# State-space scan beside an FFN: other places for the FFN jobs in the TensorE queue and in the passes

### What is the reference?

```python
xn = _layernorm(x)
# attention: a diagonal state-space scan, 16 states for each of 1024 channels
delta = softplus(einsum('btd,ed->bte', xn, Wd) + bd)
a_pos = softplus(a_log) + 0.0001
def step(state, (x_t, dt)):
    a_bar = exp(-dt * a_pos)
    state = a_bar * state + dt * b_param * x_t
    return state, state.sum(-1)
attn = einsum('btd,ed->bte', y, Wo) + bo
# ffn
real = einsum('bti,io->bto', xn, cos(theta + theta_noise))
imag = einsum('bti,io->bto', xn, sin(phi + phi_noise))
ffn = sqrt(real * real + imag * imag)
out = x + attn + ffn
```

### What does the change do?

In the last pass the FFN jobs get the places of the middle pass: seven during the scan (blocks 0 to 4, 6 and 7) and nine in the projection stage. Their results go to the same ring of buffers as in the middle pass, and not into `xn32`. In all passes the matmuls of a job issued during the scan are no longer one run of 16 ahead of the block's scan steps, but four groups of four, each issued with a scan step, behind the entries that evacuate the last block and prepare the next one. ScalarE's and GpSimd's part of the job is issued at the end of the block.

```diff
-        ring_ap = ring_ap + [xn32[:, 512 * s:512 * s + 512] for s in range(12)]
-        ring_stt = [0] * (NRING + 12)
-        ring_g = [0] * (NRING + 12)
+        ring_stt = [0] * NRING
+        ring_g = [0] * NRING
...
+            def emit_ffn_mm_part(i, g):
+                dt_, c0, wdth = cjobs[i]
+                im = g // 2
+                half = g % 2
+                src = cos_bf if im == 0 else sin_bf
+                bank = pt[im]
+                if half == 0:
+                    wait("tensor", "S", trig_s_last[0] if dt_ < 4 else trig_h1[0])
+                    wait("tensor", "S", bfree_s.get(("pt", im), 0))
+                    wait("tensor", "V", bfree_v.get(("pt", im), 0))
+                tl = None
+                for k in range(half * 4, half * 4 + 4):
+                    tl = run("tensor", lambda e, k=k, dt=dt_, c0=c0, w=wdth, b=bank, s=src: e.matmul(
+                        b[:, 0:w],
+                        s[:, k * 1024 + dt * P:k * 1024 + (dt + 1) * P],
+                        xnbf[:, k * TP + c0:k * TP + c0 + w],
+                        start=(k == 0), stop=(k == NDT - 1)),
+                        "T" if k == NDT - 1 else None)
+                if g == 1:
+                    ffn_mm[i] = (tl, None)
+                elif g == 3:
+                    ffn_mm[i] = (ffn_mm[i][0], tl)
+                    ffn_ti[0] = tl
...
-            if p == 0:
-                ffn_at = {6: [0], 7: [1]}
-                NFC = 2
-            elif p == NPH - 1:
-                ffn_at = {dt_: [2 * dt_] for dt_ in range(NDT)}
-                NFC = nch
-            else:
-                ffn_at = {0: [0], 1: [1], 2: [2], 3: [3], 4: [4],
-                          5: [], 6: [5], 7: [6]}
-                NFC = 7
+            ffn_at = ({6: [0], 7: [1]} if p == 0
+                      else {0: [0], 1: [1], 2: [2], 3: [3], 4: [4],
+                            5: [], 6: [5], 7: [6]})
+            NFC = 2 if p == 0 else 7
...
-                for jb in ffn_at.get(dt, []):
-                    emit_ffn_mm(jb)
...
-                if p == NPH - 1:
-                    aux.append(("fch", 2 * dt, 0))
-                    aux.append(("fmm", 2 * dt + 1, 0))
-                    aux.append(("fch", 2 * dt + 1, 0))
...
+                for jb in ffn_at.get(dt, []):
+                    for g_ in range(4):
+                        aux.append(("fmg", jb, g_))
...
-                if p != NPH - 1:
-                    for jb in ffn_at.get(dt, []):
-                        emit_ffn_chain(jb)
+                for jb in ffn_at.get(dt, []):
+                    emit_ffn_chain(jb)
```

More of the change, by code:

```diff
@@ L613, in ring_avail_waits @@
             def ring_avail_waits(j, eng):
[L614 to L620, removed]
                 if j < 3:
@@ L684, in rslot @@
                 return i - NRING + 3
[L686 to L692, removed]
             def emit_ffn_chain(i):
                 dt, c0, wdth = cjobs[i]
-                j = rslot2(i)
+                j = rslot(i)
                 li = i % 2
@@ L825, in _build @@
                                 bdg_ev[adt] = ("S", ev_d)
[L826 to L829, removed]
+                        elif kind == "fmg":
+                            emit_ffn_mm_part(adt, ac)
                     if hoisted:
@@ L967, in _build @@
                 slot = it % 2
-                jr = rslot2(it)
+                jr = rslot(it)
                 wait("vector", "T", tw)
```

### What did one profiled run look like?

How to read it: one execution, slowest core, us unless ns; L and a number is a source line. 1 busy time by engine, 2 the same in 40 slices (tenths; PEclk the granted TensorE clock), 3 DMA queues, 4 the chain that set the end, 5 groups by cost and what they waited for, 6 DMA issues and landing times.

```text
span 1121.7 us, 9285 instructions; the slowest of 8 cores (1114.1 to 1121.7 us)
## 1 busy us (share of the span) xinstructions
PE 588.9 (52%) x2248; PEld 248.5 (22%) x2248; DVE 820.5 (73%) x721; ACT 578.0 (52%) x924; POOL 156.0 (14%) x127
## 2 busy tenths in 40 slices
PE   2233444344477455455545556747456546655565
PEld 1111111111133221112211124433122212221133
DVE  5189888988822559999999964344889777977843
ACT  5884866667633245556665533413565545554500
POOL 2477000000012000000000011201110011001112
PEclk9965555656678675666666668957776656665689
DMA  8877000000013200000000012312000000000024
GB/s 245 223 218 217 32 28 29 19 1 1 1 57 110 84 10 1 0 1 0 1 0 1 0 39 70 106 62 71 0 1 0 1 1 0 0 1 1 0 85 126
DMA packets 36323, 51.65 MB, mean 46 GB/s; under 512 B 3120, under 2 KB 19760, under 8 KB 36272
## 3 DMA queue, kind: packets, MB, share of 16 engines
q1 hardware_dynamic: 33584, 42.68, 13.0%
q0 software_dynamic: 2688, 8.39, 2.3%
HBM read 42.67 MB, written 8.39 MB: 46 GB/s over the span
## 4 chain that ended last, share of the span: by engine, by line
DVE 39%; PE 24%; issue 17%; ACT 15%; DMA 2%; POOL 1%; DVEq 1%; ACTq 0%; SPq 0%; POOLq 0%
DVE grot L837 32%; ACT abar L784 8%; PE pd L961 6%; PE pt L657 4%; PE pt L667 4%; PE pd L296 4%; DVE sfm L975 2%; ACT bdg_bf L177 2%; DMA xsub<-xin 2%; PE pe L377 1%; PE py L989 1%; DVE xsub L439 1%; PE py L377 1%; PE pt L377 1%; PE py L875 1%
## 5 line engine op out<-in xcount | busy, mean ns | idle before, releaser
L837 DVE TENSOR_TENSOR_SCAN grot<-abar,gcar,vbuf 128x768 bf16<-128x768 f32 (+1 forms) x380 | 654.9, 1782 | 82.3 <-ACT abar L784 68.0
L784 ACT ACTIVATE abar<-delta,nega 128x768 f32<-128x768 f32 (+1 forms) x380 | 334.0, 894 | 224.6 <-DVE grot L837 223.9
L875 PE MATMUL pe<-grot,bdg_bf 128*128 128x384 bf16 x256 | 83.3, 432 | 122.9 <-DVE grot L837 122.8
L875 PE MATMUL py<-grot,bdg_bf 128*128 128x384 bf16 x256 | 83.3, 434 | 121.5 <-DVE grot L837 121.5
L296 PE MATMUL pd<-xnbf,wd_bf 128*128 128x384 bf16 (+1 forms) x368 | 100.3, 454 | 20.6 <-ACT xsub L315 14.7
L657 PE MATMUL pt<-xnbf,cos_bf 128*128 128x384 bf16 (+1 forms) x320 | 77.3, 394 | 0.0
L961 PE MATMUL pd<-ybf,wo_bf 128*128 128x384 bf16 (+1 forms) x320 | 76.6, 392 | 1.1 <-ACT ybf L915 1.1
L862 PE MATMUL py<-grot,bdg_bf 128*128 128x512 bf16 x64 | 33.1, 526 | 81.0 <-DVE grot L837 80.9
L667 PE MATMUL pt<-xnbf,sin_bf 128*128 128x384 bf16 (+1 forms) x320 | 73.6, 381 | 0.0
L862 PE MATMUL pe<-grot,bdg_bf 128*128 128x512 bf16 x64 | 34.3, 546 | 67.9 <-DVE grot L837 67.9
L296 PEld LDWEIGHTS pd<-xnbf,wd_bf 128*128 128x128 bf16 x368 | 49.8, 136 | 71.3 <-issue 64.8
(11 more groups left out here) (114 smaller groups left out, 564.6 us busy)
## 6 DMA issues: line engine op xcount, KB each, us to landing
xsub<-xin SPq DMA_DIRECT2D x14, 512.0 KB, 3.7
xres<-xin SPq DMA_DIRECT2D x32, 192.0 KB, 2.4
out<-osub POOLq DMA_DIRECT2D x32, 192.0 KB, 2.6
xres<-xin SPq DMA_DIRECT2D x8, 256.0 KB, 3.6
out<-osub POOLq DMA_DIRECT2D x8, 256.0 KB, 3.2
etmp<-tht SPq DMA_DIRECT2D x6, 256.0 KB, 4.6
r<-thn SPq DMA_DIRECT2D x6, 256.0 KB, 4.9
r<-pht SPq DMA_DIRECT2D x6, 256.0 KB, 4.2
```

The costliest lines, as they stand in the source:

```text
L784: sx = run("scalar", lambda e, sl=sl_ab, par=par, dt=dt, n=n, tp=tp: e.activation(out=abar[:, sl * TP:sl * TP + tp], in_=delta[:, par * TP ...
L837: vs = run("vector", lambda e, g=gsl, sl=sl_ab, par=par, dt=dt, n=n, tp=tp: e.tensor_tensor_scan(out=grot[:, g * TP:g * TP + tp], data0=ab ...
L875: td = run("tensor", lambda e, c=c, g=gsl, dt=dt, n=n, bb=ypair[c]: e.matmul(bb[:, 0:384], bdg_bf[:, (dt * NST + n) * P:(dt * NST + n + 1) ...
```

### What were the times without the change?

| | |
|---|---|
| median of 3 runs (lowest to highest) | 1125.37 us (1124.93 to 1129.18) |
| profiled execution: time; span of its slowest core | 1123.29 us; 1121.7 us |
| busy over the span: VectorE, TensorE, ScalarE, GpSimd | 820.5, 588.9, 578.0, 156.0 us |
| chain that ended last: VectorE, TensorE, issue, ScalarE | 39%, 24%, 17%, 15% |
| mean granted TensorE clock | 0.695 of full speed |

### Faster or slower?

Run time went down by 1.9%.

The change made the kernel faster: 1103.97 us median of 8 runs (1102.29 to 1106.36) against 1125.81 us of before, ratio 0.9806, 95% interval 0.9791 to 0.9822; 21.8 us less, where 28 us less was predicted. The gain of 1.9% is clear of the noise; whether it reaches 2% the interval leaves open.

The account below looks back on a forecast made before the run. VectorE was taken as pacemaker of the last pass's scan, interrupted by TensorE. The terms, -42 - 5 - 5 + 24 = -28 us, gave near 1097 us; the prediction was 1098 us, range 1087 to 1112 us.

Parts of the forecast that it names:

- Blocks 1 to 7 of the last pass fall from 258 to 216 us (-42): Last pass scan: with one job a block or none, 30.9 us a block instead of 36.9, 42 us less.
- the block with a job, put at the 30.9 us of a block without one: Last pass scan: TensorE has room for spaced groups of four matmuls, so 30.9 us a block was expected.
- Block 0 of the last pass loses 5 us, by the job that it loses: Last pass, block 0: 5 us less, estimated from the 6 us a block of the others.
- Grouping the matmuls saves 0.8 us a lump in the middle pass (-5): Middle pass: six unsplit runs of a job's 16 matmuls, with a projection beside them, lose about 0.8 us each, 5 us.
- What holds up the scan is TensorE, interrupted by lumps: Last pass scan: VectorE is the pacemaker but TensorE interrupts it; FFN work stands in queues the scans need; 36.9 us a block.
- Nine jobs lengthen the projection stage in full, 24 us: Final projection stage, serial on TensorE: nine jobs at 2.60 us, 23 us, plus about 1 us for a low-clock first job.
- the feared 58 us at the low clock: Projection stage: at the low clock nine jobs and nine slower output projections add about 58 us, 1131 us; chance of slower 0.05.

### Why was the prediction right, and what was mis-sized?

The main cause of the measured outcome: in the last pass ScalarE no longer stops for an FFN job in front of the next `abar`. Before, the squares of each block's second job stood in ScalarE's queue right behind that job's matmuls in TensorE's; ScalarE waited 28.9 us for FFN products in that pass, then for the GpSimd addition, and the scans waited 43.1 us for `abar`. After, ScalarE never waits for an FFN product there, and the scans wait 10.6 us. With only that part of the second job moved to the end of its block, all jobs kept in the scan, the old kernel took 1095.94 us instead of 1126.14, and the scans waited 9.2 us: no job had to leave the scan for this gain.

The prediction, point by point:

- *Blocks 1 to 7 of the last pass fall from 258 to 216 us (-42).* Right in kind; they fell to 219.5 us (-38.9). (All seven carried two jobs before, where the prediction says most of them.) The mis-sized term is the block with a job, put at the 30.9 us of a block without one. It takes 31.5 us, because the GpSimd addition runs beside the scans and delays them: four scans take 7.64 us with an addition and 6.95 us without. With the addition cut to 8 columns the block took 30.84 us. The prediction had no term for this.
- *Block 0 of the last pass loses 5 us, by the job that it loses.* It lost 4.1 us. With the jobs moved and the lumps kept it lost 2.8 us, so 1.3 us of the 4.1 are due to the groups.
- *Grouping the matmuls saves 0.8 us a lump in the middle pass (-5).* This step failed: blocks 1 to 7 there lost 0.7 us in all. The difference between blocks with and without a job was read as the price of the lump, and most of it was the addition's delay, which stays. With the jobs moved but the lumps kept the kernel took 1108.07 us against 1126.14, so 18 of the 22 us come without any groups.
- *What holds up the scan is TensorE, interrupted by lumps.* This named the wrong place. TensorE's lump counts mainly because ScalarE stops for it: with the second job's lump split into groups and nothing else changed, ScalarE still waited 16.8 us for the job's second product, the scans 24.3 us for `abar`, and the kernel took 1110.68 us, 15.5 us less than before; with the lump kept and the ScalarE part moved it took 30.2 us less. The number survived because the price of a block was read from measured blocks of the middle pass, in which the job's ScalarE part already stood at the end of the block. The prediction gives no weight to that move, which is the source of the gain: its number was right in part by luck.
- *Nine jobs lengthen the projection stage in full, 24 us.* It grew by 23.1 us: 2.60 us for a job's two products nine times is 23.4 us. The granted clock was 1.00 of full speed from 1032 to 1098 us, where a product takes 1.30 us, so the feared 58 us at the low clock did not come. Only the first 5 us had a clock of 0.59.

The terms forecast -28 us and the stages give -20.6; the difference is 4.3 us in the middle pass, 3.1 in blocks 1 to 7 of the last, 0.9 in its block 0, less 0.9 in the projection stage. All four terms were put too high. The remaining 1.2 us up to the measured 21.8 are not explained. The two profiled cores are 19.9 us apart in span, so the rest of the program took 0.7 us more after the change: the middle pass began 3.0 us earlier, and the stage between the middle and the last scan, where the chain waits for loads of `xin`, took 3.8 us more.

What stays open: whether groups and a late ScalarE part together, with all 16 jobs in the scan, beat 1095.94 us was not tried.

### What carries over to other kernels?

When an engine that feeds the pacemaker also handles a side job, look at the place of the side job's first instruction in its queue: put it where its input is sure to be ready, and not where the engine reaches it while the input is still being made. Ask of a wait "who is late, and for what" one step further back (VectorE for ScalarE, ScalarE for TensorE) before moving work to another stage; work moved into a serial stage is paid there in full. To price a side job, change one of its parts at a time, since a difference between two stretches holds all of its parts at once.

### What did the runs show of the hardware?

GpSimd and VectorE got in each other's way. An addition of 384 columns took 0.98 us where no scan ran and 2.21 us beside one, and the four scans beside it together lost 0.69 us. Cut to 8 columns it still took 1.42 us beside a scan, against 0.19 us without one, and there the scans lost nothing. The additions of a projection stage, without scans, in the groups by line of the whole change and of the run with 8 columns (count, then busy us and mean ns):

```profile
L723 POOL TENSOR_TENSOR abar<-r,i 128x384 f32<-128x384 f32 x6 | 5.9, 984 | 11.9 <-ACT i L715 11.9
```

```profile
L723 POOL TENSOR_TENSOR abar<-r,i 128x8 f32<-128x8 f32 x6 | 1.1, 190 | 11.9 <-ACT i L715 11.9
```

Beside the scan the short addition began at 464.84 us, inside a scan, and ended at 466.26 us, about where that scan ended.

The Trainium skill, "SBUF — State Buffer", section "Who interferes with whom", says that a VectorE instruction with two inputs in SBUF contends with a GpSimd instruction that reads SBUF, and its section "Summary: rules for kernel authors" that the second of the two to issue blocks fully until the first finishes. The traces agree with this, without proving it: the addition seems to sit out the scan under way, 1.42 us even for 8 columns, and the next scan seems to sit out the addition, 0.69 us.
